# Softmax denominators from sums of four chunks, the fourth added by an accumulating DMA

### What is the reference?

```python
x = L0_attn_x
x = x + _layernorm(attn(_layernorm(x)))
x = x + _layernorm(_layernorm(x) @ (weight * scale_weight[:, None]).T + bias)

def attn(x):
    q, k, v = jnp.split(x @ w_attn.T, [512, 544], axis=2)
    q, k = rotary(q), rotary(k)          # per head of q; k is shared
    scores = jnp.einsum('bhqd,bkd->bhqk', q, k) * 32 ** (-0.5)
    attn = jax.nn.softmax(scores, axis=-1)
    out = jnp.einsum('bhqk,bkd->bhqd', attn, v)
    return out @ w_out.T
```

### Which lines change?

Sums are of four chunks in place of three or two, so a group has four sums and four totals in place of six. In all groups but the last GpSimd adds three chunks with two instructions, then issues a DMA transfer that adds the fourth chunk to the sum in SBUF; the consumers wait for the transfer's semaphore. In the last group GpSimd and VectorE add all four chunks by instructions. The totals' places in STEPS move, and GpSimd's loop over pairs of groups is unrolled.

```diff
@@ -46,18 +46,16 @@
 PRING = 8
 MAXUNITS = HG * UT * KB // 2
 
-SUM_ENDS = [2, 5, 8, 11, 13, 15]
-SUMS = len(SUM_ENDS)
-SUM_STARTS = [0] + [end + 1 for end in SUM_ENDS[:-1]]
-TRIPLES = sum(end - start == 2 for start, end in zip(SUM_STARTS, SUM_ENDS))
-assert SUM_ENDS[-1] == KC - 1 and SUMS % 2 == 0
+PER_SUM = 4
+SUMS = KC // PER_SUM
+assert SUMS % 2 == 0
 
 
 
 STEPS = ("wsstss", "uusswsusu", "swsusus", "wssuustsu",
-         "suswss", "uusstssw", "sswss", "uusswss",
-         "uusswsus", "uswsusus", "wsususs", "ustsususw",
-         "sususwus", "sususwsu", "sustssw", "sstssw")
+         "suswss", "uussssw", "sswss", "uusswss",
+         "uustswsus", "uswsusus", "wsususs", "ussususw",
+         "stususwus", "sususwsu", "susssw", "ssssw")
 UNITS = [step.count("u") for step in STEPS]
 
 LATE_TOTALS = sum(step.count("t") for step in STEPS[:PV_LAG])
@@ -261,7 +259,7 @@
 
         def sum_of(c):
 
-            return next(i for i, end in enumerate(SUM_ENDS) if c <= end)
+            return c // PER_SUM
 
         def unit_at(g, k):
 
@@ -284,26 +282,25 @@
         def wait_sums(eng, g, i):
 
             if isinstance(g, int) and g == NG - 1:
-                wait(eng, chunks_summed, g * SUMS + i // 2 + 1)
-                wait(eng, last_summed, (i + 1) // 2)
+                wait(eng, last_summed[i % 2], i // 2 + 1)
             else:
-                wait(eng, chunks_summed, g * SUMS + i + 1)
-
-        def add_chunks(eng, on, g, b, i, two, whole, triples):
-
-            start, end = SUM_STARTS[i], SUM_ENDS[i]
+                wait(eng, sum_landed[i % 2], 16 * (g * SUMS // 2 + i // 2 + 1))
+
+        def chunk_of(b, c):
+
+            return probs[:, (b * KC + c) % PRING, :]
+
+        def add_chunks(eng, on, g, b, i, count, added, before, whole=None):
+
             at = chunk_sum[:, i % 2, :]
-            ring = [(b * KC + c) % PRING for c in range(start, end + 1)]
-            eng.wait_ge(exp_done, HG * (g * KC + start + 2))
+            start = i * PER_SUM
             wait(eng, den_done, g * SUMS + i - 1)
-            first = on.tensor_tensor(at, probs[:, ring[0], :], probs[:, ring[1], :], ALU.add)
-            if len(ring) == 3:
-                first.then_inc(two, 1)
-                eng.wait_ge(two, triples + 1)
-                eng.wait_ge(exp_done, HG * (g * KC + end + 1))
-                on.tensor_tensor(at, at, probs[:, ring[2], :], ALU.add).then_inc(whole, 1)
-            else:
-                first.then_inc(whole, 1)
+            for n in range(1, count):
+                eng.wait_ge(exp_done, HG * (g * KC + start + n + 1))
+                if n > 1:
+                    eng.wait_ge(added, before + n - 1)
+                done = on.tensor_tensor(at, chunk_of(b, start) if n == 1 else at, chunk_of(b, start + n), ALU.add)
+                done.then_inc(added if n + 1 < count or whole is None else whole, 1)
 
         def qkv_ps(slot):
 
@@ -431,17 +428,25 @@
             def turn(j):
                 for b in range(2):
                     g = 2 * j + b
-                    mine = range(0, SUMS, 2 if isinstance(g, int) and g == NG - 1 else 1)
-                    triples = 0
-                    for i in mine:
-                        add_chunks(pool, nc.gpsimd, g, b, i, two_summed, chunks_summed, g * TRIPLES + triples)
-                        triples += SUM_ENDS[i] - SUM_STARTS[i] == 2
+                    if isinstance(g, int) and g == NG - 1:
+                        for i in range(0, SUMS, 2):
+                            add_chunks(pool, nc.gpsimd, g, b, i, PER_SUM, added, (PER_SUM - 2) * (g * SUMS + i // 2),
+                                       last_summed[0])
+                        break
+                    for i in range(SUMS):
+                        before = (PER_SUM - 2) * (g * SUMS + i)
+                        add_chunks(pool, nc.gpsimd, g, b, i, PER_SUM - 1, added, before)
+                        pool.wait_ge(added, before + PER_SUM - 2)
+                        pool.wait_ge(exp_done, HG * (g * KC + (i + 1) * PER_SUM))
+                        pool.dma_start(chunk_sum[:, i % 2, :], chunk_of(b, (i + 1) * PER_SUM - 1),
+                                       accum_op=ALU.add).then_inc(sum_landed[i % 2], 16)
 
             pool.wait_ge(wout_split, 1)
             nc.gpsimd.tensor_tensor(wout_lo[:], wout[:], wout_hi[:].bitcast(F32), ALU.subtract).then_inc(wout_split, 1)
             pool.wait_ge(wout_split, 2)
             pool.wait_ge(q_turned, TILES)
-            span(pool, 1, 1, PAIRS, turn)
+            for j in range(PAIRS):
+                turn(j)
 
             def slots(j):
                 for u in range(4):
@@ -723,9 +728,10 @@
                             first += UNITS[c]
                             if UNITS[c] and first == MAXUNITS:
                                 negate(g + 1)
-                        if not more and c in SUM_ENDS[1::2]:
+                        if not more and c % (2 * PER_SUM) == 2 * PER_SUM - 1:
                             i = sum_of(c)
-                            add_chunks(dve, nc.vector, g, b, i, last_two_summed, last_summed, i // 2)
+                            add_chunks(dve, nc.vector, g, b, i, PER_SUM, last_added, (PER_SUM - 2) * (i // 2),
+                                       last_summed[1])
                         if c == TAKE_STEP and before:
                             invert(g - 1)
                             finish(g - 1)
```

More of the change, by code:

```diff
@@ L202, in build @@
         pv_done = sem("pv_done")
[L203 to L206, removed]
+        added = sem("added")
+        sum_landed = [sem(f"sum_landed{i}") for i in range(2)]
+        last_added = sem("last_added")
+        last_summed = [sem(f"last_summed{i}") for i in range(2)]
         den_done = sem("den_done")
```

### What did one profiled run look like?

The page is one execution under the profiler, slowest core; times in us unless marked ns, Lnnn a source line. Parts: engine busy times, 40 slices in busy tenths (PEclk is TensorE's granted clock), DMA queues, the critical chain, the costliest instruction groups (busy, mean ns, idle before and its releaser), DMA issues.

```text
span 1258.8 us, 18485 instructions
## 1 busy us (share of the span) xinstructions
PE 1150.9 (91%) x5856; PEld 575.7 (46%) x5856; DVE 930.8 (74%) x1002; ACT 710.8 (56%) x1273; POOL 791.5 (63%) x231
## 2 busy tenths in 40 slices
PE   6988989898989999998989898989898989888996
PEld 6973534344443434343434343434343434334884
DVE  6988667778786868686868686868686868546776
ACT  5530656555656565565556565656565656574564
POOL 2360667677776767676768676867676858652443
PEclk9985899999999999999999999999999999999999
DMA  4310000010101010101010101010101010005541
GB/s 140 107 52 5 21 7 20 1 26 1 26 1 26 0 26 0 26 0 26 0 26 0 26 0 27 0 26 0 27 0 26 0 26 1 1 1 170 169 147 50
DMA packets 35981, 38.89 MB, mean 31 GB/s; under 512 B 4560, under 2 KB 21584, under 8 KB 35920
## 3 DMA queue, kind: packets, MB, share of 16 engines
q1 hardware_dynamic: 35920, 38.23, 10.5%
HBM read 12.78 MB, written 4.19 MB: 13 GB/s over the span
## 4 chain that ended last, share of the span: by engine, by line
PE 67%; DVE 17%; issue 10%; POOL 2%; ACT 1%; DMA 1%; SPq 0%; DVEq 0%; POOLq 0%; ACTq 0%
PE s_ps L865 19%; PE mx_ps L809 16%; PE o_ps L874 16%; PE mx_ps L791 8%; DVE max_part L632 7%; PE den_ps L885 6%; DVE neg_parts L690 5%; DVE rden L698 4%; PE s_ps L781 1%; PE mx_ps L865 1%; POOL o_t L460 1%; PE o_ps L781 1%; DVE o_sb L703 1%; DMA x_in<-x 0%; PE mx_ps L854 0%
## 5 line engine op out<-in xcount | busy, mean ns | idle before, releaser
L632 DVE TENSOR_REDUCE max_part<-mx_ps 128x1 f32<-128x1024 f32 x502 | 588.3, 1218 | 244.4 <-PE mx_ps L809 244.3
L567 ACT ACTIVATE probs<-s_ps 128x512 f32<-128x512 f32 x960 | 544.1, 597 | 348.1 <-PE s_ps L865 323.0
L299 POOL TENSOR_TENSOR chunk_sum<-probs 128x2048 f32<-128x2048 f32 x93 | 425.0, 4570 | 325.4 <-ACT probs L567 229.7
L865 PE MATMUL s_ps<-q_op,k_op 98*128 98x512 f32 x980 | 402.4, 454 | 3.9 <-DMA q_op<-neg_t 2.9
L809 PE MATMUL mx_ps<-k_op,q_op 96*128 96x512 f32 x1004 | 326.3, 418 | 19.8 <-DVE max_part L632 18.9
L865 PEld LDWEIGHTS s_ps<-q_op,k_op 98*128 98x128 f32 x980 | 179.5, 196 | 306.9 <-ACT probs L567 245.6
L304 POOL TENSOR_TENSOR chunk_sum<-chunk_sum,probs 128x2048 f32<-128x2048 f32 x62 | 287.4, 4636 | 9.0 <-POOL chunk_sum L299 5.9
L874 PE MATMUL o_ps<-probs,v_sb 128*32 128x512 f32 x2048 | 283.7, 634 | 1.2 <-ACT o_sb L533 1.2
L809 PEld LDWEIGHTS mx_ps<-k_op,q_op 96*128 96x128 f32 x1004 | 188.9, 196 | 94.1 <-DVE max_part L632 59.5
L885 PE MATMUL den_ps<-chunk_sum,ones 128*32 128x512 f32 x768 | 112.7, 662 | 2.4 <-POOL chunk_sum L304 2.4
L874 PEld LDWEIGHTS o_ps<-probs,v_sb 128*32 128x32 f32 x2048 | 43.4, 111 | 107.0 <-issue 73.6
(11 more groups left out here) (79 smaller groups left out, 817.5 us busy)
## 6 DMA issues: line engine op xcount, KB each, us to landing
q_op<-q_hi SPq DMA_DIRECT2D x128, 64.0 KB, 2.0
x_in<-x SPq DMA_DIRECT2D x16, 256.0 KB, 2.7
q_op<-q_lo SPq DMA_DIRECT2D x64, 64.0 KB, 2.0
att_t<-q_hi SPq DMA_DIRECT2D x16, 256.0 KB, 3.2
att_t<-q_lo SPq DMA_DIRECT2D x16, 256.0 KB, 3.3
xe_in<-x SPq DMA_DIRECT2D x16, 256.0 KB, 2.7
out<-o_t SPq DMA_DIRECT2D x16, 256.0 KB, 2.2
wqkv<-w_qkv_t SPq DMA_DIRECT2D x4, 288.0 KB, 4.5
```

The lines of the kernel that those rows point to most:

```text
L299: first = on.tensor_tensor(at, probs[:, ring[0], :], probs[:, ring[1], :], ALU.add)
L567: nc.scalar.activation(probs[:, i % PRING, h * QB:(h + 1) * QB], s_ps[:, h % 2, :], ACT.Exp, scale=SCALE).then_inc(exp_done, 1)
L632: nc.vector.tensor_reduce(max_part[:, h * UT + u, keys:keys + 1], unit_room(g, k), AX.X, ALU.max).then_inc(mx_reduced, 1)
L865: nc.tensor.matmul(dst, k_op[:, c * P:(c + 1) * P], q_op[:, b, h, :], start=True, stop=True).then_inc(qk_done, 1)
```

### How long did it take before?

| | before |
|---|---|
| median of 3 runs | 1261.24 us (1259.95 to 1262.4) |
| span of the profiled execution | 1258.8 us |
| TensorE busy | 1150.9 us, 91% |
| VectorE busy | 930.8 us, 74% |
| ScalarE busy | 710.8 us, 56% |
| GpSimd busy | 791.5 us, 63% |
| mean granted TensorE clock | 0.943 |
| two groups, from one copy of `den_ps` to the next but one | 527.1 to 657.2 us |

### What was predicted before the run?

TensorE was taken to set the pace within a group, 37.6 us bounding the gain; -0.3 for totals and 1.5 for GpSimd's timing gave net 1.2 us in 15 groups, 18 us, plus 2 in the last: 1243 us, range 1220 to 1272.

### Did it help?

The kernel needs nearly the same time, 0.42% more.

The changed kernel takes 1267.47 us (median of five runs, 1267.36 to 1267.81) against 1261.78 us for the kernel before on the same chip: a ratio of 1.0042, 95% interval 1.0029 to 1.0054. It is slower by 5.7 us.

The account below looks back on a forecast made before the run.

Parts of the forecast that it names:

- I credit 1.5 us per group: GpSimd's next add begins a chunk later, behind VectorE's product of o_sb, which it no longer holds: 1.5 us gained per group.
- The rival it named: Without step 5's total, GpSimd's add holds VectorE's product 4.6 us; TensorE waits 2 us more per group: 1295 us; slower 0.23.
- -0.3 us per group: Totals alone: three lost ones credited 0.6 us each, two gained in steps 8 and 12 costing 1.06 us each.
- the upper bound: Dropping 32 of 96 denominator totals, 1.17 us each on TensorE, saves at most 37.6 us.
- scores left without a total between them wait for ScalarE: Scores without a filler wait for ScalarE's two exponentials, 1.09 us, so lost totals are credited only 0.6 us each.
- The transpose of the maxima: Behind step 14's lost total; already waits for VectorE, 52.1 us over 16 groups, would wait longer, so that total counts nothing.
- the room that was forecast: The accumulating 1 MB transfer lands in an estimated 10.8 us; the ring asks for the sum 15 us later: it fits.
- 2 us in the last group: Gain credited to the last group, beside 18 us in the other 15 groups.

### Why was the prediction wrong?

The forecast was 1243 us, a gain of 18 (its own terms, 18 us in 15 groups and 2 in the last, add up to 20, or 1241 us); measured were 1267.47 us, on the other side of the kernel before. That this lies inside its range of 1220 to 1272 us is owed to the width of the range, not to the mechanism.

**The main cause.** In a group VectorE has two instructions on the attention output `o_sb` that read two tiles in SBUF: the product with the reciprocal of the denominators, and two steps later the subtraction that gives `q_lo`, the low part of the rounded output. A 4.6 us add of GpSimd that runs meanwhile holds either until it ends. The change freed the first (3.02 to 0.69 us) and put an add on the second (0.68 to 4.55 us). TensorE's wait for the reductions behind them (0.86 us before, 1.42 after) and the 4 us at half clock that follow came later in the group and cost as much, and 13 groups took 843.54 us in place of 843.35. With the subtraction moved one step later, and nothing else changed, the same kernel took 1220.18 us: with the collision gone it was 47 us faster. The Trainium skill's page "SBUF — State Buffer", section "Who interferes with whom", states that a VectorE instruction with two SBUF inputs contends with a GpSimd instruction that reads SBUF, that the ports they share are an exclusive lock, and that the order of issue decides who is blocked. The trace agrees: both blocked instructions end about half a microsecond behind GpSimd's add, and the reductions, which read PSUM, keep their 1.22 us beside it.

**The step that failed: "I credit 1.5 us per group" for GpSimd's later add.** In its place the groups gained nothing, 843.54 against 843.35 us over 13 of them. The mechanism, an add of GpSimd that holds VectorE, was right and was applied to one instruction only. The forecast quoted the subtraction at 539.71 us as the measure of an undisturbed instruction and did not ask whether the shifted adds would now cover it. In the kernel before, that subtraction ran in the gap between two adds, from 539.68 to 542.83 us; one chunk later, two adds stand from 534.48 to 543.80 us with 0.14 us between them. The rival it named had the first of the two as the victim, at 1295 us; that product was free in fact, but narrowly: it started at 533.86 us, 0.62 us ahead of the add.

**The totals.** The forecast had them at -0.3 us per group and the upper bound at 37.6 us. Their busy time fell by 44 us, but no run isolates what that was worth. That scores left without a total between them wait for ScalarE came true: 1.1 us per group, where the kernel before has 0.7 us in all of its groups together. The kernel before with both instructions freed and its totals kept took 1238.63 us, the changed kernel with both freed 1220.18 us, each against a kernel before of 1261 to 1263 us; their difference of 1.7 us per group is about that of the wait for the maxima, 4.0 against 2.0 us. That leaves little for the totals, which fits the -0.3 but does not show it.

**The transpose of the maxima** was to wait longer. It waits less: 3.3 us per group before (36.0 us in 11), 2.0 us after (22.2 in 11). GpSimd's adds set this wait, too. The cast ahead of the transpose is held until an add ends (571.32 and 571.28 us in a group of the kernel before, 573.20 and 573.16 after), and with the adds at new places it is held for less. Free of them it takes 0.18 us; 11 casts of the kernel before, and all 16 of the changed kernel (busy us, mean ns):

```profile
L690 DVE CAST neg_parts<-neg_max 128x16 fp32r<-128x16 f32 x11 | 43.5, 3950 | 0.4
```

```profile
L695 DVE CAST neg_parts<-neg_max 128x16 fp32r<-128x16 f32 x16 | 33.6, 2101 | 0.6
```

**The transfer** has the room that was forecast: 7.0 us to land against an estimate of 10.8 and 15 us of room. The Trainium skill's page "DMA: Bandwidth & Descriptors", section "Anatomy of one DMA — SWDGE (gpsimd) path", gives as its fit 2.0 us plus the bytes at 436 GB/s, by which an estimate for 1 MB is 4.4 us; the accumulating transfer took 7.0, so that here the measurement decides.

**The end of the program** was credited with 2 us in the last group. It lost time instead. Two adds on VectorE stand behind the last chunks where there was one, and the add ahead of them is held to 6.72 us by GpSimd's adds, so TensorE waits 4.44 us for the last sum and its clock is 0.57 in the 4 us after; the last two copies of `den_ps` (the denominators, copied once per group) are 39.9 us apart in place of 37.5. With the last group's sums and totals put back as they were the wait was gone, but a fall of the clock in step 5 of that group took as much and the kernel stayed at 1268.03 us; how much of the 2.4 us belongs to the wait stays open. And GpSimd's drain takes 6.3 us in place of 1.4 after 60 transfers and ends the program 2.7 us behind the last store, which the forecast did not have at all. With the groups unchanged, these two terms, 2.4 and 2.7 us, are most of the 5.7 us that the kernel lost.

### What carries over to other kernels?

When a change moves a long GpSimd instruction, list all of VectorE's instructions on SBUF tiles that it may meet at its new place, not only the one that it met at the old; here two with two SBUF inputs were held, and a cast with one as well. A gap of 3 us between two adds was all that a short subtraction lived on. Here one constant, the step in which the output is rounded, turned a loss of 6 us into a gain of 41 against the kernel before. A wait of one or two microseconds can cost several, because the granted clock may fall behind it: read the clock of the stage after the wait, too.

### What did the runs show that was not expected?

- GpSimd's drain at the end takes 1.37 us with no transfer issued by GpSimd, 1.46 us after one and 6.29 us after sixty, whether of 16 KB or of 1 MB; it can end the program.
- The same wait does not always bring the clock down: after 2.40 us of waiting in step 5 of the last group it stayed at 1.00 in the kernel before, and after 2.38 us in the changed kernel with the old last group put back it fell to 0.50 and was up again some 6 us later.
- The accumulating transfer of 1 MB from SBUF to SBUF lands in 7.0 us (median of 60), and issuing it keeps GpSimd for 0.88 us.
